# Attention's normed tokens turned by VectorE blocks and HBM; the values' product moved between keys and queries; VectorE's extra steps in a new order

**Profiler page.** How to read it: one execution, slowest core, us unless ns; L and a number is a source line. 1 busy time by engine, 2 the same in 40 slices (tenths; PEclk the granted TensorE clock), 3 DMA queues, 4 the chain that set the end, 5 groups by cost and what they waited for, 6 DMA issues and landing times.

```text
span 1071.8 us, 18735 instructions
## 1 busy us (share of the span) xinstructions
PE 1059.0 (99%) x6794; PEld 962.3 (90%) x6794; DVE 914.4 (85%) x1887; ACT 526.4 (49%) x1490; POOL 50.0 (5%) x68
## 2 busy tenths in 40 slices
PE   9999999999999999999999999999999999999998
PEld 5999899999999989999998888998989899999897
DVE  6788888888888888889787898888888888889887
ACT  6764655746657546557554634343333333333332
POOL 0000000000000000000000000101011010101010
PEclk9999999999999999999999999999999999999999
DMA  7455355454464453654436522253423233323213
GB/s 236 148 164 174 101 170 167 138 161 159 148 193 129 159 176 118 186 166 143 158 129 205 138 81 82 80 158 99 129 73 118 85 118 99 119 84 93 84 54 116
DMA packets 166172, 143.08 MB, mean 133 GB/s; under 512 B 28736, under 2 KB 162880, under 8 KB 166080
## 3 DMA queue, kind: packets, MB, share of 16 engines
q1 hardware_dynamic: 166080, 141.88, 42.7%
HBM read 77.27 MB, written 64.57 MB: 132 GB/s over the span
## 4 chain that ended last, share of the span: by engine, by line
PE 80%; DVE 10%; DMA 5%; ACT 2%; SPq 2%; issue 1%; DVEq 0%
PE ps L259 61%; PE ps L686 5%; PE ps L727 4%; PE ps L721 4%; PE ps L707 4%; DMA moved<-work 3%; DMA r_gate<-moved 1%; DVE work L1596 1%; DVE work L1559 1%; DVE work L1555 1%; SPq L409 1%; DVE work L1607 1%; DVE r_k L1534 1%; PE ps L835 1%; DMA work<-kept_w 1%
## 5 line engine op out<-in xcount | busy, mean ns | idle before, releaser
L259 PE MATMUL ps<-r_k,r_gate_up 128*128 128x512 f32 x768 | 188.2, 393 | 3.6 <-DVE work L1596 3.4
L259 PEld LDWEIGHTS ps<-r_k,r_gate_up 128*128 128x128 f32 x768 | 140.4, 188 | 35.0 <-DVE work L1596 8.6
L259 PE MATMUL ps<-r_o,onT 128*128 128x256 f32 x768 | 107.3, 289 | 0.0
L259 PE MATMUL ps<-r_h,r_k 128*128 128x512 f32 (+1 forms) x393 | 105.2, 403 | 0.0
L1118 ACT ACTIVATE r_v<-work 128x512 fp32r<-128x512 f32 x64 | 40.5, 633 | 130.2 <-DVE work L1596 130.2
L259 PEld LDWEIGHTS ps<-r_q,r_v 128*128 128x128 f32 x768 | 98.9, 191 | 6.1 <-issue 1.6
L259 PE MATMUL ps<-r_q,r_v 128*128 128x256 f32 x768 | 102.7, 283 | 0.0
L259 PE MATMUL ps<-r_h,r_q 128*128 128x512 f32 x384 | 98.2, 391 | 0.0
L943 ACT ACTIVATE work<-ps 128x128 f32<-128x128 f32 x256 | 67.2, 278 | 62.1 <-PE ps L727 62.1
L259 PE MATMUL ps<-r_v,r_h 128*128 128x512 f32 x384 | 97.5, 390 | 0.0
L259 PEld LDWEIGHTS ps<-r_o,onT 128*128 128x128 f32 x768 | 96.3, 191 | 0.1
(11 more groups left out here) (155 smaller groups left out, 2049.5 us busy)
## 6 DMA issues: line engine op xcount, KB each, us to landing
moved<-work SPq DMA_DIRECT2D x63, 512.0 KB, 2.9
r_gate<-moved SPq DMA_DIRECT2D x252, 128.0 KB, 2.5
kept_h<-work SPq DMA_DIRECT2D x31, 384.0 KB, 2.6
work<-kept_h SPq DMA_DIRECT2D x124, 96.0 KB, 2.3
work<-in_L_attn_hidden_states SPq DMA_DIRECT2D x16, 512.0 KB, 5.2
kept<-work SPq DMA_DIRECT2D x9, 514.0 KB, 4.7
kept_h<-work SPq DMA_DIRECT2D x9, 512.0 KB, 3.5
kept_xq<-work SPq DMA_DIRECT2D x8, 512.0 KB, 5.5
```

The lines of the kernel that those rows point to most:

```text
L259: done = pe.matmul(out_ap, a, b, start=first and n == 0, stop=last and n == 2, skip_group_check=skip)
```

**Timings so far.**

| what | before |
|---|---|
| timed runs | 1071.27 us (1068.82 to 1071.99) |
| the profiled execution: its time, its span | 1073.53 us, 1071.8 us |
| busy share of the span: PE, DVE, ACT | 99%, 85%, 49% |
| PE and DVE busy, 200 to 250 us | 49.73 and 44.94 us of 50 |
| PE busy and granted clock, 550 to 600 us | 47.94 us of 50, 0.97 |
| a 128x512 ScalarE copy out of PSUM (L919) | 600 ns |
| 128x1024 VectorE add (L1314) | 1092 ns |

**Task.**

```python
xn = layernorm(x)
h  = rmsnorm(xn, attn_norm_w)                 # x * rsqrt(mean(x*x) + eps) * w
q, k, v = h @ Wq, h @ Wk, h @ Wv              # 8 heads of 128
for chunk of 128 tokens:                      # per batch and head
    attn = where(causal, q @ k.T, 0)
    o = attn @ v + q @ S;  S = S + k.T @ v
x2 = xn + rmsnorm(o, out_norm_w) @ Wo
s  = x2 + (silu(rms(x2) @ Wgate) * (rms(x2) @ Wup)) @ Wdown
g  = silu(fp4_linear(silu(fp4_linear(xn, w_gate)) * fp4_linear(xn, w_up), w_down))
out = x + s * g
```

**Patch.** The normed tokens of the next block are turned by VectorE (`turn_blocks` into the buffer of the raw tokens), stored to HBM behind the key exchange's store, read back in four parts and rounded into `hT` by ScalarE and VectorE from SBUF. The norm weight, which was a factor at the rounding of `hT`, is now a factor of Wq, Wk and Wv at the start. Values are made between keys and queries, one step later than before, and TensorE waits for their copy in the same step. The pieces of VectorE's other work change places. At the end of attention the loads for the first FP4 product come first in the queue, and half of that product stands in the last step. In the networks' stage one multiplication of the quantization stands behind `mlp_product` instead of ahead of it.

```diff
@@ sync: exchange
                     sp.dma_start(moved.rearrange("b p x -> p b x"), leaving.rearrange("p b i x -> p b (i x)"))\
                       .then_inc(moved_out, 16)
+                    if next_h is not None:
+                        sp.wait_ge(h_turned, KD + next_h)
+                        sp.dma_start(kept_h[next_h % HALVES].rearrange("a p x -> p a x"),
+                                     in_quads(x_in.rearrange("p c d -> p (c d)"))).then_inc(h_stored, 16)
...
+                        turns_h = h == CH - 1 and n + 1 < BLOCKS
                         exchange(t0 + j + 2, t0 + j if not first or j else None,
-                                 t0 + j - 1 if not first or j >= LAG else None)
+                                 t0 + j - 1 if not first or j >= LAG else None, next_h=n + 1 if turns_h else None)
+                        if turns_h:
+                            if 1 <= n <= PIECES:
+                                sp.wait_ge(grid_read, n)
+                            if n:
+                                sp.wait_ge(xq_ready, n)
+                            sp.wait_ge(h_stored, 16 * (n + 1))
+                            load_turned(xq_new, kept_h[(n + 1) % HALVES], h_loaded)
...
+                    if final and j == STEPS - CH + 1:      (moved up, ahead of the store of h2)
+                        ... loads of raw_gate4 and xq_in
-                    if h == CH + 1:
+                    if h == (CH + 1 if n == BLOCKS - 1 else CH + 2):
                         sp.wait_ge(h2_turned, n + 1)
@@ tensor: score_and_project
-                    if h == CH and ahead:
-                        pe.wait_ge(hT_ready, (n0 + s) * KD + 2 * KD)
...
-                    if not (final and last):
+                    if final and last:
+                        pe.wait_ge(w4_ready, 2 * KD)
+                        gate_up4(0, 0, (0,), (0,))
+                    else:
                         pe.wait_ge(k_perm_ready, t0 + j + 1)
                         project(wk, B_K, h_next, s_next, k_done)
+                    v = values_of(b, j)
+                    if v is not None:
+                        if h == CH + 1:
+                            pe.wait_ge(hT_ready, (n0 + s) * KD + 2 * KD)
+                        pe.wait_ge(v_ready, t0 + j - 1 + CH)
+                        values(*v)
+                    if not (final and last):
                         project(wq, B_Q, h_next, s_next, q_done)
-                    pe.wait_ge(v_ready, min(CH, STEPS - j) + t0 + j if final else t0 + j + CH)
-                    if ahead or h < CH:
-                        values(*((1, h, s) if h < CH else (0, h - CH, 1 - s)))
+                    pe.wait_ge(v_ready, min(t0 + j, batches * STEPS - CH) + CH)
@@ tensor: attend
-                    if h == CH - 1 and ahead:
-                        pe.wait_ge(h_ready, n0 + s + 2)
-                        pe.wait_ge(k_perm_ready, t0 + j + 2)
-                        turn_h(0)
-                        pe.wait_ge(attn_ready, t0 + j + 1)
-                        turn_h(1)
@@ scalar
-                    act.activation(hT[:, parity, HI, k, :], ps[:, banks[k], :], ACT.Copy,
-                                   scale=nw_attn[:, k:k + 1]).then_inc(hT_hi, 1)
+                def turned_hi(parity, n):
+                    act.wait_ge(h_loaded, 16 * QUADS * n)
+                    for k in range(KD):
+                        act.activation(as_tokens(hT[:, parity, HI, k, :]), landed(xq_new, k), ACT.Copy).then_inc(hT_hi, 1)
...
+                    v = values_of(b, j)
+                    if v is not None:
+                        copy_v(t0 + j + CH, *v[0:2])
+                    if not (final and last):
                         copy_q(t0 + j + 2, (j + 1) % 2)
-                    if ahead or h < CH:
-                        copy_v(t0 + j + CH + 1, *((1, h) if h < CH else (0, h - CH)))
...
                         for k in range(KD):
                             weights4_hi(2 + k, raw_gate4[:, k, :])
+                        xT_hi_of(0, range(KD))
@@ vector: early_extras, late_extras
                     if h == 0 and rounds_piece:
-                        dve.wait_ge(xq_ready, n)
-                        fp4_grid(piece, grid_w, mine)
+                        fp4_scales(piece, piece, scale, mine)
...
-                    if h == 3:
-                        x2_factor(n + 1, mine)
+                    if h == CH - 1 and ahead:
+                        dve.wait_ge(h_ready, n + 2)
+                        turn_blocks(x_in.rearrange("p c d -> p (c d)"), h_flat, h_turned)
...
-                    if h == (0 if final else CH):
-                        if n:
-                            dve.wait_ge(xq_ready, n)
-                        fp4_scales(x_of_block, xq_new, x_scale, mine)
...
-                    if h == CH - 1 and ahead:
-                        turned_lo(0, 1 - s, n * KD + KD + 1)
-                        turned_lo(1, 1 - s, n * KD + KD + 2)
+                    if h == CH - 1:
+                        x2_factor(n + 1, mine)
+                    if h == CH and ahead:
+                        turned_lo(1 - s, n + 1)
+                    if h == CH + 1 and not final:
...
+                        fp4_apply(x_of_block, xq_new, x_scale, mine)
+                        dve.wait_ge(h_stored, 16 * (n + 1))
+                        fp4_grid(xq_new, grid_x, mine)
+                    if h == CH + 2 and not final:
+                        fp4_add(xq_new, grid_x, mine)
+                        fp4_add(xq_new, grid_x, mine, ALU.subtract)
@@ vector: networks
                         quantize_scale(data, mine)
                         mlp_product(n, 2 * c)
+                        quantize_apply(data, mine)
```

More of the change, by code:

```diff
@@ L90, in build @@
                         for name in ("kept_xq", "kept_h2"))
+    kept_h = nc.dram_tensor("kept_h", (HALVES, QUADS, P, KD * CH * QUAD), F32).ap()
     kept_h4 = nc.dram_tensor("kept_h4", (2, QUADS, P, T4 * QUAD), F32).ap()
@@ L267, in build @@
         B_TURN = B_V
-        H_BANKS, FIRST_H_BANKS = (B_K, B_SCORE), (B_STATE, B_SCORE)
+        FIRST_H_BANKS = (B_STATE, B_SCORE)
         LAG, ROLL = 2, 3
@@ L289, in build @@
         hT_hi, hT_ready = sem("hT_hi"), sem("hT_ready")
+        h_stored, h_loaded = sem("h_stored"), sem("h_loaded")
+        grid_read = sem("weight_grid_read")
         q_done, q_ready = sem("q_done"), sem("q_ready")
@@ L372, in banks4, with values_of @@
             if n == 0 and c == 0:
-                return ((B_GATE4, B_SCORE), (B_GATE, B_UP4))[e]
+                return ((B_GATE, B_SCORE), (B_GATE4, B_UP4))[e]
             return B_GATE4, UP4_BANKS[e]
+        def values_of(b, j):
+            h, s = j % H, j // H
+            if 0 < h <= CH:
+                return 1, h - 1, s
+            if h == 0:
+                return (0, CH - 1, s) if b or j else None
+            return (0, h - CH - 1, 1 - s) if b * HALVES + s < BLOCKS - 1 else None
         with nc.Block() as block:
@@ L389, in _, with exchange @@
                 sp.dma_start(x_in, x_blocks[1]).then_inc(x_loaded, 16)
-                def exchange(value, o=None, turned_o=None, again=True):
+                def exchange(value, o=None, turned_o=None, again=True, next_h=None):
                     if not again:
@@ L439, in attention_transfers @@
                         sp.dma_start(kept_xq[n].rearrange("a p x -> p a x"), in_quads(h_flat)).then_inc(xq_stored, 16)
-                    if h == CH + 1:
[L441 to L444, removed]
-                        if n:
-                            sp.wait_ge(piece_ready, n)
-                        load_piece(n, range(QUADS // 2) if h == CH + 1 else range(QUADS // 2, QUADS))
                     if final and j == STEPS - CH + 1:
@@ L456, in attention_transfers @@
                         load_turned(xq_in, kept_xq[0], xq_loaded)
+                    if h == (CH + 1 if n == BLOCKS - 1 else CH + 2):
+                        sp.wait_ge(h2_turned, n + 1)
+                        sp.dma_start(kept_h2[(n + BLOCKS - 1) % BLOCKS].rearrange("a p x -> p a x"), in_quads(h_flat))\
+                          .then_inc(h2_stored, 16)
+                    if h in (CH + 1, CH + 2) and n < PIECES:
+                        if n:
+                            sp.wait_ge(piece_ready, n)
+                        load_piece(n, range(QUADS // 2) if h == CH + 1 else range(QUADS // 2, QUADS))
                     if final and j == STEPS - LAG:
@@ L594, in _ @@
             def _(pe):
[L595 to L600, removed]
                 def project(w, bank, h, parity, done_sem):
@@ L668, in _, with gate_up4 @@
                 pe.wait_ge(q_ready, 1)
+                def gate_up4(n, c, halves=(0, 1), networks=(0, 1)):
+                    for e in halves:
+                        m = n * 2 * CH + 2 * c + e
+                        gate_bank, up_bank = banks4(n, c, e)
+                        both = ((wgate4, gate_bank, gate4_done), (wup4, up_bank, up4_done))
```

(176 more changed lines are left out.)

**Estimate beforehand.** The prediction took TensorE, busy 99% of the span, to bound the kernel. It summed 1071.3 - 6.1 (turnings gone) + 4 (waits) - 2 (end of attention) = 1067.2 us, range 1062 to 1074.

**Effect.** Change in run time: +0.64%.

The kernel after took 1078.56 us (median of 5 runs, 1076.69 to 1083.78) against 1071.27 us (5 runs, 1068.82 to 1074.73): ratio 1.0064, 95% interval 1.004 to 1.0088. It is slower by 7.3 us.

A forecast was written before the change was run, and what follows sets the result against it.

The forecast's parts named there:

- 6.1 us of TensorE's work gone: Attention: eight transposes of normed tokens leave TensorE, 0.87 us a block, 6.1 us for seven blocks.
- 2 us gained where attention ends: End of attention: earlier FP4 weight loads and half a product fill the hole where TensorE stands 1.3 us; some 2 us.
- I take 4 us back: Attention: TensorE's wait for the values' copy, partly hidden, with the added 512 KB store pushing the same way; 4 us lost.
- one step with 0.3 us of room: Undisturbed attention step: ScalarE's two operations end at 225.6, TensorE's eighteen products at 225.9, so the copy just fits.
- one or two late steps a block: Attention: steps where the copy comes late, as one 0.7 us late; one or two a block, within the 4 us.
- The way to the other side: Attention: copy's wait or delayed key exchange costs over 0.2 us in each of 64 steps, 13 us, 1076 us; slower 0.14.
- a few tenths: Start of the kernel: it may lose a few tenths of a us to the norm weights.
- VectorE's 9.2 us of new transposes: Attention: two block transposes a block on VectorE, 1.31 us, 9.2 us in all; off the chain on average, some will show.

The follow-up runs named there:

- the copy first: Kernel after with ScalarE's copy of the values ahead of its rounding of the turned output, TensorE's wait kept in all 64 steps: 1063.25 us, ratio to before 0.9914.

**Why the prediction was wrong.**

The forecast was 1067.2 us, faster; measured were 1078.56 us, slower, outside the range of 1062 to 1074. The change was read as 6.1 us of TensorE's work gone, 4 us given back to waits, and 2 us gained where attention ends.

**The main cause of the slowdown** is that TensorE's program waits in every step that makes values, 60 of the 64, ahead of the state shares, for the copy of the values made in that same step, while ScalarE's program has that copy behind a rounding whose input VectorE delivers late. With this order alone put into the kernel before, it took 1082.5 us against 1072.5: 10 us. With ScalarE's two operations swapped in the kernel after and nothing else touched, it took 1063.25 us in place of 1078.56: 15.3 us. In one step of the kernel after (h = 6 of a block's eight heads, 0 to 7) the values' product was complete at 232.0 us, the copy began at 234.16, and TensorE stood 1.40 us. Most of these waits were for nothing that the step reads: with the wait taken out of 45 steps the kernel took 1069.5 us. The Trainium skill, "PSUM — Partial Sum Buffer", section "Engine vs sequencer instructions", calls the queues of ScalarE and VectorE strictly first in, first out. The trace agrees: ScalarE stood idle for 1.84 us, and in the last 1.6 of them the copy's input was ready.

**"I take 4 us back" for the copy's wait and the delayed exchange: the step that failed.** The mechanism was named, with the right links, and the size was wrong: 15.3 us for the copy's wait alone, nearly four times the term. The sum took one step with 0.3 us of room for the rule and one or two late steps a block for the exception. In the same trace of the kernel before, VectorE's transpose ended too late for the rounding and the copy, less than 1.2 us ahead of the state shares, in 36 of 56 steps, about five in each block. With the order alone put in, TensorE's weight loads waited for the copy in 31 steps; in the kernel after, where VectorE's other work has changed places and the turned tokens' transfers are new, in 41. Why the cost is 15.3 us there and 10 us without them was not taken apart. The way to the other side that the prediction named, more than 0.2 us in every step, 13 us and 1076 us, comes close to what took place.

**The removed turnings: left as forecast, their full worth not shown.** 56 matmuls are gone, and the step that held them (h = 3) fell from 9.78 to 9.25 us, 0.53 of the 0.87 us that were to leave it. No run put the turnings back alone.

**The networks' stage: left out of the sum.** One multiplication of 0.9 us moved behind the product that TensorE waits for. With it put back ahead, the kernel took 1086.0 us, 7.5 us more; the networks' part of the trace was 6.2 us longer. The sum had no term for it, since TensorE was busy 49.6 us of every 50 there. Its matmuls' short waits for that product in the kernel before, 2.6 us in 7 waits, are only part of what was gained: its weight loads waited for it too, 7.4 us in 14 waits. The Trainium skill, "Trainium Kernel Development and Optimization", section "Performance Expectations", calls matmul busy time a bad metric for how close a kernel is to its roofline, because matmuls are pipelined. The distance to the roofline was not measured here, but the busy share did hide these microseconds: it was 99% in the kernel before and is 99% with the copy first, 9 us faster.

**The end of attention: 2 us expected, none seen.** From the scores of step 59 to the first gate product it took 49.4 us before and 50.0 after. The wait that was aimed at did shrink, ScalarE's for the FP4 weights from 2.5 to 0.7 us. With the copy first the stretch took 48.6 us, 0.8 less than before, but with the order of the values alone, without the earlier loads, it took 48.1, so no gain can be put down to them. **The start: a few tenths, in keeping with the runs.** Without the wait for the norm weights the kernel took 0.8 us less, which the noise does not tell from nothing, although the profiled execution of the kernel after lost 4.6 us there.

The sum with the measured terms is 1071.3 - 6.1 - 7.5 + 15.3 + 0.8 = 1073.8 us, 4.8 us short of the 1078.6 measured; the terms come from kernels whose runs scatter by 3 to 7 us, so this rest is rough. About 4 us of it lie in attention also without the copy's wait: 508.7 us from step 3 to step 59 with the copy first, against 510.9 - 6.1 = 504.8. They stood mostly in the step at h = 4, 9.50 us against 8.94. Moving the store of the turned tokens behind the exchange's loads brought that step to 9.02, while the next rose from 8.91 to 9.25, and the time stayed (1063.8 against 1063.3). The prediction had said that some of VectorE's 9.2 us of new transposes would show, and gave it no term. Whether they, VectorE's changed order or the traffic set this rest is open.

**What to carry to other kernels.**

A new wait of the engine that bounds the kernel can cost what stands ahead of the awaited operation in its own engine's program, and not only the operation itself (0.6 us here, once a step). Follow it back over two engines before you place it, and put the copy that is waited for ahead of the one that waits. Slack read from one undisturbed step of the old schedule says little: count in the trace how many steps have less than the new chain needs (36 of 56 here). A busy share of 99% can hide several us of short waits that a small change of order gives back.

**What the runs showed of the hardware.**

A small load that is issued among large ones at the start can land at very different times. Three loads of 1 KB and less follow one another there. The first two took 4.3 to 4.4 us and 4.0 to 4.3 us from issue to landing in all eight profiled executions. The last, of 0.5 KB, took 3.8 to 3.9 us in five of them, 4.8 and 5.8 in two, and 7.9 in that of the kernel after, where ScalarE could begin only at 11.26 us. The large loads issued behind it were late there too (the 1 MB load took 14.9 us against 11.5 in the kernel before), so what came behind was held up as well, and not this load alone; why is open. One profiled start is no measure of a start's cost.
